# A fused LayerNorm, attention and quantized-matmul kernel: the first stage reordered, and the other key slots moved by one block

## What was changed

Statistics and root of a block are taken one block ahead of its normalization, and the epsilon goes into the root as its bias. `xn_tm` has three half-block buffers instead of two, `xnt_o` two pair buffers instead of three. The projection of heads 0 and 1 (in pieces of 256 columns), K, V and the transposes of V are jobs that are laid between the groups of transposes of later blocks; those of the last step follow the last block. The weight loads wait for the first loads of x. The second panel of Wq is loaded in the first stage. Slot 8+i holds chrono block 2i-1 (i = 0: block 15, which is biased out) on half 0 and 2i on half 1; before it was 2i+1 on half 0. Only the own diagonal blocks are masked. The reciprocals and the normalization of the previous unit stand between the masks by tile distance.

```diff
 def chrono_k(half, kb):
-    return 2 * kb + half if kb < 8 else 2 * (kb - 8) + 1 - half
+    return 2 * kb + half if kb < 8 else (2 * (kb - 8) - 1 + half) % NT
...
-                diag = kb % 8 - 4 * r
+                diag = kb - 4 * r
...
+        stage_jobs = {
+            1: [("q", 0, 0)],
+            2: [("kv", 0), ("q", 0, 1), ("vt", 0)],
+            3: [("kv", 1), ("vt", 1), ("kv", 2), ("vt", 2)],
+            4: [("kv", 3), ("vt", 3), ("q", 0, 2)],
+            5: [("kv", 4), ("vt", 4), ("q", 0, 3)],
+            6: [("kv", 5), ("vt", 5), ("q", 1, 0)],
+            7: [("kv", 6), ("vt", 6), ("q", 1, 1)],
+            8: [("kv", 7), ("q", 1, 2), ("vt", 7), ("q", 1, 3)],
+        }
...
         def gpsimd_program(e):
+            e.wait_ge(sem["xld0"], 16)
+            e.dma_start(out=ring[0][:], in_=panel_source(0)).then_inc(sem["ring0"], 16)
+            e.wait_ge(sem["xld1"], 16)
             e.dma_start(out=wkv[:], in_=wkv_d).then_inc(sem["wkv"], 16)
             e.dma_start(out=masks[:], in_=masks_d).then_inc(sem["masks"], 16)
-            e.dma_start(out=ring[0][:], in_=panel_source(0)).then_inc(sem["ring0"], 16)
+            e.wait_ge(sem["xld2"], 2 * 16)
+            e.dma_start(out=ring[1][:], in_=panel_source(1)).then_inc(sem["ring1"], 16)
...
         def vector_program(e):
+            for t in range(2):
+                statistics(t)
+                inverse_deviation(t)
+                if t == 0:
+                    apply(0)
+            for t in range(2, NT):
+                statistics(t)
+                apply(t - 1)
+                inverse_deviation(t)
+            apply(NT - 1)
...
+                done = 0 if u >= 1 else 5
+                for t in masked:
+                    while done < min(t["T"] - unit["first"] - LAG, 5):
+                        if done < 4:
+                            reciprocal_part(u - 1, done)
+                        else:
+                            normalize(u - 1)
+                        done += 1
+                    mask_tile(t)
...
         def scalar_program(e):
+            root(0)
+            root(1)
             for t in range(NT):
-                e.wait_ge(sem["var"], t + 1)
-                e.activation(lnmv[:, 2:3], lnmv[:, 1:2], AF.Sqrt).then_inc(sem["std"], 1)
+                if t + 1 < NT and t >= 1:
+                    root(t + 1)
                 for g in range(4):
...
+                    stage_evacs(t, g)
+            for g in range(8):
+                stage_evacs(NT + g // 4, g % 4)
...
         def tensor_program(e):
             for t in range(NT):
-                x_transpose(t)
-                if t % 2 == 0 and t >= 2:
-                    v_transpose(t // 2 - 1)
-                if t % 2 == 1:
-                    kv_project(t // 2)
-            v_transpose(7)
+                for g in range(4):
+                    x_transpose(t, g)
+                    stage_matmuls(t, g)
+            for g in range(8):
+                stage_matmuls(NT + g // 4, g % 4)
...
-            q_matmuls(0, range(64))
-            q_matmuls(1, range(64))
```

More of the change, by code:

```diff
@@ L137, in build_bias, with build_masks @@
     return out.astype(np.float32)
[L140 to L143, removed]
+def build_masks():
+    return np.triu(np.ones((128, 128), dtype=np.float32))
 SEMS = ("xld0", "xld1", "xld2", "bias", "masks", "ident", "wkv", "ring0", "ring1", "ring2", "ring3", "ring4",
         "xt0", "xt1", "sc0", "sc1", "sc2", "out0", "out1",
-        "ones", "bn", "var", "std", "rcp", "xn", "xtr", "xev", "kvmm", "kvev", "vtr", "vtev",
-        "qmm", "qev", "smm", "exp", "mask", "av", "rec", "norm", "deq", "fmm", "omm", "oev")
+        "ones", "eps", "bn", "std", "rcp", "xn", "xtr", "xev", "kvmm", "kvev", "vtr", "vtev",
+        "q0mm", "q0ev", "qmm", "qev", "smm", "exp", "mask", "av", "rec", "norm", "deq", "fmm", "omm", "oev")
 def build_nc():
@@ L162, in build_nc @@
     ident_d = nc.dram_tensor("ident", [128, 128], F32, kind="ExternalInput").ap()
-    masks_d = nc.dram_tensor("masks", [128, 256], F32, kind="ExternalInput").ap()
+    masks_d = nc.dram_tensor("masks", [128, 128], F32, kind="ExternalInput").ap()
     bias_d = nc.dram_tensor("bias", [128, NSEG], F32, kind="ExternalInput").ap()
@@ L175, in build_nc @@
         ones = en(nc.sbuf_tensor("ones_s", [128, 128], BF16))
-        masks = en(nc.sbuf_tensor("masks_s", [128, 256], BF16))
+        masks = en(nc.sbuf_tensor("masks_s", [128, 128], BF16))
         bias = en(nc.sbuf_tensor("bias_s", [128, NSEG], F32))
         scl = en(nc.sbuf_tensor("scl", [128, 3 * 128], F32))
-        ring = [en(nc.sbuf_tensor("ring0_s", [128, D], BF16))]
+        ring = [en(nc.sbuf_tensor(f"ring{i}_s", [128, D], BF16)) for i in range(2)]
         st1 = ExitStack()
         en1 = st1.enter_context
-        xnt_o = en1(nc.sbuf_tensor("xnt_o", [128, 3 * 32 * 256], BF16))
+        en1(nc.sbuf_tensor("qat01", [128, 2 * 1024], BF16))
+        xn_tm = en1(nc.sbuf_tensor("xn_tm", [128, 3 * 2048], BF16))
+        xnt_o = en1(nc.sbuf_tensor("xnt_o", [128, 2 * 32 * 256], BF16))
         wkv = en1(nc.sbuf_tensor("wkv_s", [128, 2 * D], BF16))
         xblk = en1(nc.sbuf_tensor("xblk", [128, 3 * D], F32))
-        xn_tm = en1(nc.sbuf_tensor("xn_tm", [128, 2 * 2048], BF16))
         vtmp = en1(nc.sbuf_tensor("vtmp", [128, 256], BF16))
-        lnst = en1(nc.sbuf_tensor("lnst", [128, 48], F32))
-        lnag = en1(nc.sbuf_tensor("lnag", [128, 2], F32))
-        lnmv = en1(nc.sbuf_tensor("lnmv", [128, 4], F32))
+        lnst = en1(nc.sbuf_tensor("lnst", [128, 2 * 48], F32))
+        lnag = en1(nc.sbuf_tensor("lnag", [128, 4], F32))
+        lnsd = en1(nc.sbuf_tensor("lnsd", [128, 4], F32))
+        eps = en1(nc.sbuf_tensor("eps_s", [128, 1], F32))
         psA_tr = en1(nc.psum_tensor("psA_tr", [128, 2048], BF16))
@@ L197, in build_nc @@
         qat = en(nc.sbuf_tensor("qat", [128, NH * 1024], BF16))
-        ring += [en(nc.sbuf_tensor(f"ring{i}_s", [128, D], BF16)) for i in range(1, RING)]
+        ring += [en(nc.sbuf_tensor(f"ring{i}_s", [128, D], BF16)) for i in range(2, RING)]
         st2 = ExitStack()
@@ L220, in ring_landed, with job_matmuls, stage_share @@
             return sem[f"ring{n % RING}"], (n // RING + 1) * 16
+        stage_jobs = {
[8 rows of a table added]
+        }
+        def job_matmuls(job):
+            return {"kv": 64, "q": 32, "vt": 2}[job[0]]
+        def stage_share(t, g):
+            jobs = stage_jobs.get(t // 2, [])
+            total = sum(job_matmuls(j) for j in jobs)
+            k = t % 2 * 4 + g
+            lo, hi = total * k // 8, total * (k + 1) // 8
+            share, at = [], 0
+            for j in jobs:
+                n = job_matmuls(j)
+                a, b = max(lo - at, 0), min(hi - at, n)
+                if j[0] == "vt":
+                    if lo <= at < hi:
+                        share.append((j, 0, n))
+                elif a < b:
+                    share.append((j, a, b))
+                at += n
+            return share
+        q0_jobs = [j for w in sorted(stage_jobs) for j in stage_jobs[w] if j[0] == "q"]
         def sync_program(e):
@@ L255, in gpsimd_program @@
         def gpsimd_program(e):
+            e.memset(eps[:], 1e-5).then_inc(sem["eps"], 1)
             e.memset(ones[:], 1.0).then_inc(sem["ones"], 1)
             e.dma_start(out=ident[:], in_=ident_d).then_inc(sem["ident"], 16)
+            e.wait_ge(sem["xld0"], 16)
+            e.dma_start(out=ring[0][:], in_=panel_source(0)).then_inc(sem["ring0"], 16)
+            e.wait_ge(sem["xld1"], 16)
             e.dma_start(out=wkv[:], in_=wkv_d).then_inc(sem["wkv"], 16)
             e.dma_start(out=masks[:], in_=masks_d).then_inc(sem["masks"], 16)
-            e.dma_start(out=ring[0][:], in_=panel_source(0)).then_inc(sem["ring0"], 16)
+            e.wait_ge(sem["xld2"], 2 * 16)
+            e.dma_start(out=ring[1][:], in_=panel_source(1)).then_inc(sem["ring1"], 16)
             e.wait_ge(sem["xn"], 32)
-            for n in range(1, 96):
+            for n in range(2, 96):
                 if n >= RING:
                     m = n - RING
-                    if m < 32:
-                        e.wait_ge(sem["qmm"], 2 * (m + 1))
+                    if m < 2:
+                        e.wait_ge(sem["q0mm"], 4 * (m + 1))
+                    elif m < 32:
+                        e.wait_ge(sem["qmm"], 2 * (m - 1))
                     elif m % 2 == 0:
@@ L275, in vector_program, with statistics @@
         def vector_program(e):
-            for t in range(NT):
-                b3 = t % 3
+            def statistics(t):
+                b3, b2 = t % 3, t % 2
                 e.wait_ge(sem[f"xld{b3}"], (t // 3 + 1) * 16)
-                if t >= 1:
-                    e.wait_ge(sem["xn"], 2 * t)
+                if t >= 2:
+                    e.wait_ge(sem["rcp"], t - 1)
                 for c in range(8):
-                    ins = e.bn_stats(lnst[:, c * 6:(c + 1) * 6],
```

(117 more changed lines are left out.)

32 lines of the change are left out of this document (16 added, 16 removed).

## What the kernel has to compute

```python
xn  = (x - mean(x)) / sqrt(var(x) + 1e-5)            # per token
q   = xn @ Wq                                        # 32 heads of 128
k,v = split(xn @ Wkv)                                # one K and one V head of 128
s   = q @ k.T / sqrt(128) + slope[h] * (kpos - qpos) # keys at or before the query only
att = softmax(s) @ v @ Wo
ffn = xn @ ((w_q - 128) * scales).T                  # scales per 32 inputs
out = x + att + ffn
```

## The kernel as it stood

| What | Before |
|---|---|
| time, median of 3 runs | 1892.8 us |
| the profiled execution: its time / its span on the slowest core | 1890.85 us / 1888.9 us |
| busy over the span: TensorE, VectorE, ScalarE | 1758.3, 673.6, 511.1 us |
| TensorE busy from 50 to 75 us and from 175 to 200 us, of 25 | 14.44, 13.96 us |
| granted TensorE clock in these two stretches | 0.59, 0.80 |
| granted clock from 225 us on | 0.97 to 1.00 |
| VectorE busy from 125 to 150 us, of 25 | 16.39 us |
| DMA busy share: 25 to 50 us, 125 to 150 us | 0.99, 0.44 |
| TensorE idle before weighted sums, for masked tiles | 11.8 us |
| first score of the attention, about | 259 us |

### One profiled run, no edit

One profiled execution on the slowest core, in us unless ns is written; L12 is line 12 of the kernel. 1 busy time (PEld: TensorE's weight loads), 2 busy tenths in 40 slices (PEclk: granted clock), 3 DMA queues, 4 the chain that ended last, 5 costly groups with the idle time before them and its releaser, 6 DMA issues.

```text
span 1888.9 us, 26551 instructions; the slowest of 8 cores (1885.9 to 1888.9 us)
## 1 busy us (share of the span) xinstructions
PE 1758.3 (93%) x9447; PEld 892.8 (47%) x9447; DVE 673.6 (36%) x1152; ACT 511.1 (27%) x1017; POOL 52.8 (3%) x104
## 2 busy tenths in 40 slices
PE   3455699999999999999989999999999999999999
PEld 2444545555555545445534444444444444444444
DVE  4666325555444444444463112212212221221220
ACT  2333235556655555555560000000000000000000
POOL 0000000000000000000000000000000000000000
PEclk9777799999999999999999999999999999999999
DMA  9634442232222211222213565555556556555640
GB/s 234 228 151 168 74 87 57 53 61 46 46 45 46 45 35 34 46 45 46 45 23 71 111 136 115 100 128 117 109 116 132 117 99 130 115 109 118 128 100 23
DMA packets 30651, 174.20 MB, mean 92 GB/s; under 512 B 3520, under 2 KB 7744, under 8 KB 16064
## 3 DMA queue, kind: packets, MB, share of 16 engines
q0 software_dynamic: 14256, 102.87, 31.9%
q1 hardware_dynamic: 16272, 69.65, 10.0%
HBM read 258.58 MB, written 16.78 MB: 146 GB/s over the span
## 4 chain that ended last, share of the span: by engine, by line
PE 89%; DVE 4%; ACT 2%; DMA 2%; issue 2%; DVEq 0%; ACTq 0%; SPq 0%
PE ps_o L551 23%; PE ps_o L560 23%; PE ps_q L493 23%; PE ps_av L522 5%; PE ps_sum L522 5%; PE ps_sc L506 5%; DMA xblk<-x 2%; DVE lnst L282 2%; PE psA_k L461 2%; PE psA_v L461 1%; DVE xn_tm L297 1%; ACT expb L416 1%; PE psA_tr L446 1%; ACT xnt_o L393 1%; ACT xnt L393 0%
## 5 line engine op out<-in xcount | busy, mean ns | idle before, releaser
L493 PE MATMUL ps_q<-xnt,ring_s 128*128 128x512 bf16 x2048 | 550.5, 379 | 0.7 <-ACT vt L378 0.7
L416 ACT ACTIVATE expb<-ps_sc,bias_s 128x128 bf16<-128x128 f32 (+3 forms) x847 | 404.8, 495 | 293.0 <-PE ps_sc L506 285.9
L560 PE MATMUL ps_o<-qat,ring_s 128*128 128x512 bf16 x2048 | 447.2, 379 | 0.0
L551 PE MATMUL ps_o<-xnt,ring_s 128*128 128x512 bf16 x2048 | 447.2, 379 | 0.0
L551 PEld LDWEIGHTS ps_o<-xnt,ring_s 128*128 128x128 bf16 x2048 | 200.6, 98 | 241.2
L560 PEld LDWEIGHTS ps_o<-qat,ring_s 128*128 128x128 bf16 x2048 | 200.1, 98 | 241.9
L361 DVE TENSOR_TENSOR outst<-ps_o,xt_s 128x512 f32<-128x512 f32 x64 | 41.2, 686 | 709.8 <-PE ps_o L560 709.8
L493 PEld LDWEIGHTS ps_q<-xnt,ring_s 128*128 128x128 bf16 x2048 | 194.0, 98 | 153.0 <-issue 0.9
L307 DVE RECIPROCAL recb<-ps_sum 128x128 f32<-128x128 f32 x256 | 231.6, 933 | 46.4 <-PE ps_sum L522 46.4
L320 DVE TENSOR_TENSOR expb<-expb,masks_s 128x128 bf16<-128x128 bf16 x512 | 109.0, 214 | 366.6 <-ACT expb L416 362.8
L522 PE MATMUL ps_av<-expb,vt 128*128 128x128 bf16 (+3 forms) x775 | 219.5, 296 | 12.2 <-DVE expb L320 11.8
(11 more groups left out here) (35 smaller groups left out, 309.0 us busy)
## 6 DMA issues: line engine op xcount, KB each, us to landing
xblk<-x SPq DMA_DIRECT2D x16, 2048.0 KB, 10.3
ring_s<-wq POOLq DMA_DIRECT2D x32, 1024.0 KB, 9.0
ring_s<-wqi POOLq DMA_DIRECT2D x32, 1024.0 KB, 11.5
ring_s<-wo POOLq DMA_DIRECT2D x32, 1024.0 KB, 8.9
xt_s<-xt SPq DMA_DIRECT2D x32, 512.0 KB, 12.0
out<-outst SPq DMA_DIRECT2D x32, 512.0 KB, 11.5
wkv_s<-wkv POOLq DMA_DIRECT2D x1, 2048.0 KB, 32.5
scl<-scales SPq DMA_DIRECT2D x32, 64.0 KB, 11.2
```

Source lines behind the costliest of these rows:

```text
L416: ins = e.activation(expb[:, T % ESLOTS * 512 + a * 128:T % ESLOTS * 512 + b * 128], ps_sc[:, T % 2 * 512 + a * 128:T % 2 * 512 + b * 128] ...
L493: ins = e.matmul(ps_q[:, c * 512:(c + 1) * 512], ring[h % RING][:, dt * 128:(dt + 1) * 128], xnt[:, dt * 1024 + c * 512:dt * 1024 + (c + 1 ...
L551: ins = e.matmul(ps_o[:, p0 + c * 512:p0 + (c + 1) * 512], ring[nf % RING][:, dt * 128:(dt + 1) * 128], xnt[:, dt * 1024 + c * 512:dt * 10 ...
L560: ins = e.matmul(ps_o[:, p0 + c * 512:p0 + (c + 1) * 512], ring[no % RING][:, h * 128:(h + 1) * 128], qat[:, h * 1024 + c * 512:h * 1024 + ...
```

## Expected

Until 259 us a loop of waits, no engine, was taken to bound the kernel; loads of x would then pace it. Sum: 1892.8 - 65 (first stage) - 13 (slots) - 5 (masks) = 1810 us, range 1790 to 1834.

## Timing with the edit

New time over old: 0.9547, so faster.

The changed kernel takes 1812.93 us (median of four runs, 1812.45 to 1813.41). The kernel before took 1902.73 us in the same comparison (median of four, 1891.38 to 1930.04), a ratio of 0.9547 with a 95% interval of 0.9473 to 0.9621. So the change gives 77 to 80 us. The profiled spans say the same: 1888.9 us before, 1811.5 us after, 77.4 us less.

A forecast was written before the change was run, and what follows sets the result against it.

The forecast's parts named there:

- Heads 0 and 1 in the stage's idle time: First stage: the two heads' projection, 27.8 us, leaves the path, as part of the 65 us by which attention starts earlier.
- What paces a block: First stage: the load of x, issued one block period ahead and landing in 9.2 us, sets 9.6 us per block.
- The start: Start of first stage: block 1 of x, landing only at 52.8 us behind the weights, comes earlier; block 5 about 62 us.
- The tail: End of first stage: after block 15's normalization at 173 us, transposes and the last 128 job matmuls take about 20 us.
- The moved slots: Attention: the new slots drop 13 tiles and 83 block pairs, three times 128 columns at 54 ns each, 13 us.
- The waits for masks: Attention: half of the masks go, saving perhaps 5 of the 11.8 us waited for them.
- TensorE at half clock: First stage, the slower case: 29 us a pair, attention starts at 262 us, and with more waits for exponentials 1896 us.
- the loop of waits: First stage until 259 us: normalize, transpose, project K and V, evacuate, then the next root; 25.6 us a pair of blocks.

## Looking back

### Why the prediction was right, point by point

The kernel went from 1891 us in undisturbed runs (1902.73 is the median of all four in the comparison) to 1812.93 us. Forecast were 1810 us, with a range of 1790 to 1834: 65 us less for the first stage, 13 for the moved slots, 5 for the masks. Measured are 55, 13.6 and 9.

**The main cause.** In the kernel before, the root that a block's normalization needs stood on ScalarE behind the evacuations of K and V, and these behind the transposes and 64 matmuls of TensorE: VectorE waited 49.3 us for roots between 60 and 205 us, and a block took 12.8 us from block 3 to block 15. After the change it waits 10.2 us, and a block takes 9.4. That is 41 of the 77 us of the spans. With statistics, root and normalization put back in one go, the root back behind the copies of the block before, and the other jobs left between the transposes, a block takes 11.6 us and the kernel 23 us more; so about 27 of the 41 us come from taking statistics and root one block ahead. The remaining 15 us are found by subtraction and no run isolates them: K and V laid beside the transposes, less what the jobs of heads 0 and 1 cost in the same loop.

**Heads 0 and 1 in the stage's idle time.** The step was: their 27.8 us leave the path. It held for two thirds of them: put back behind the stage they cost 18.5 us. 7.0 us of them stand behind the last block in any case, and without them in the stage block 15 comes 1.3 us earlier. From block 15's statistics to the first score it took 52.0 us before and takes 39.1 after, 12.9 us less; with the heads behind, 58.6.

**What paces a block.** The step was: a load has one block period, takes 9.2 us, more than VectorE's 8.4, hence 9.6 us a block. This failed as a mechanism for the later blocks. From 60 us on, only blocks 5 to 7 waited for loads on the slowest core (8.2 us in all; after 100 us no core waited more than 1.5). From block 11 to block 15 the statistics start at 130.94, 140.04, 147.87, 157.00 and 164.83 us, 8.5 us apart on average: 7.8 us of VectorE's own work and, every second block, 1.1 us for a root. The loads took 8.4 us at the median and were hardly waited for, because periods of 7.8 and 9.1 us alternate: each load had 7.8 us of work and one wait for a root, 9.1 us in all, between its issue and its use. The margin is thin: with the jobs of heads 0 and 1 taken out the waits for roots up to block 15 shrank by 3.5 us and those for loads grew by 2.2. The forecast pace came near the measured 9.4 us because other losses took its place, which was luck: the loads of blocks 5 to 7, and the two K and V projections laid into one step (blocks 6 and 7), in which VectorE waited 6.8 us for two roots while TensorE needed until 123 us, a part of it at a granted clock of 0.76 (100 to 110 us).

**The start.** The step was: block 1 landed only at 52.8 us behind the weights, and will land earlier. It was a misreading. The chain gives a load by its tile, not by its block; this was block 3, and blocks 1 and 2 had begun at 25.34 and 38.59 us. With the weights issued first again, the changed kernel takes 1812.0 us, the same. The start is worth nothing; block 3 begins at 52.97 and 52.42 us. The rows of the DMA agree: from 25 to 50 us its share is 0.99 before and 1.00 after, at 252 and 237 GB/s, so another order of the same loads had no idle time to use. Block 5 came at 70.6 us, not 62.

**The tail.** About 20 us were forecast from the end of block 15's normalization to the first score, for its transposes and the last 128 job matmuls; it is 27 (176.9 to 203.9 us). TensorE was still 3.2 us busy with block 14's jobs, and half of that step's jobs stand between block 15's transposes (180.1 to 189.1 us). The first stage gave 55 us where 65 were forecast: the normalization of block 15 ended 4 us later than forecast, and the tail was 7 us longer.

**The moved slots.** The step was: 83 block pairs at three times 54 ns, 13 us. This holds: the attention up to the last projection matmul takes 695.8 us with the slots alone put back and 682.2 us as changed, 13.6 us. By the Trainium skill, TensorE: Matmul & The Clock Gate, "Wait — 56ns, not 53.3ns?", back-to-back matmuls start 55.6 ns apart at 128 columns and 215.7 at 512, warm. The trace agrees: 217 ns at 512 (27.80 us for 128), and 56 ns at 128 (0.45 us for eight transposes).

**The waits for masks.** The step was: half of the masks go, perhaps 5 of the 11.8 us. Beyond the columns the attention gave 9 us (22.5 less 13.6), of which the waits before weighted sums show 6.8 (11.8 to 5.0 us); where the other 2 went is open. Most of the 9 came by another part of the change. The new order of reciprocals, dequantization and masks gives 7.2 us: with the old slots and all masks the attention shrank from 741.7 to 734.5 us. Before, masks stood twice behind a dequantization of 4.4 us, and TensorE waited 3.35 and 3.36 us; after, once, 3.58 us. The 256 masks themselves are worth 1 to 3 us; with them kept and multiplied by ones the kernel took 1816.24 us. The order was in the diff and was given no term. The attention gave 22.5 us where 18 were forecast, which made good part of the 10 us missing in the first stage.

**TensorE at half clock**, the way to a slower kernel (1896 us, by 29 us a pair), did not come. From 125 us on the granted clock is 1.00 with TensorE busy 21.8 of 25 us, where it was 0.66 to 0.80 with 14 of 25 before. By the Trainium skill, TensorE: Matmul & The Clock Gate, "What's actually happening", the throttled state is the default and activity releases it; the trace agrees, as with the heads' jobs taken out the clock was 0.81 from 125 to 150 us. In the changed kernel TensorE was idle from 94.8 to 99.0 us and its clock from 100 to 105 us was near the lower of its two levels, at full speed again from 105 us:

```profile
100.00:105.00 5.00, 5.00 (x30) 3.77 (x29) 4.83 (x10) 1.67 (x2) 0.00 (x0) 0.52 0.70 256
105.00:110.00 5.00, 5.00 (x56) 4.59 (x54) 2.78 (x3) 2.19 (x3) 0.00 (x0) 1.00 0.55 197
```

So the total was right because the loop of waits was read rightly, and as close as it was by luck: a start that gained nothing and a tail too short left the first stage 10 us short, and an order of VectorE's work that was not priced gave 7 us.

### What to carry to other kernels

When an engine that paces a stage waits for a tiny result of another engine, look for what stands ahead of that result in the other's order; here VectorE waited 49 us for roots of 0.2 us each, and taking them one block ahead was worth more (23 us) than filling idle time with 28 us of matmuls (18.5 us). A row of the chain names a tile and not which of its uses it is: match a load to its block on the engine's timeline before pricing it. Every reordering in a diff gets its own term, also where it looks like bookkeeping: a long instruction ahead of short ones that another engine waits for can cost nearly its length, here 3.4 us for 4.4.

### What the runs showed of the hardware

- The two cores of a pair do not get their loads at the same time. In the changed kernel the even cores reach the first score at 202.3 to 203.9 us and the odd ones at 198.3 to 199.2; in other runs the order in a pair is reversed. It grows in the stretch in which weights and x are loaded together: block 3 starts at 52.42 us on core 0 and at 51.01 on core 1, block 7 at 92.14 us on core 0 and at 88.20 on core 1. The Trainium skill, HBM Reference, "Specifications (TRN2)", says that the two cores of a domain share its bandwidth, which fits; that this is why one is ahead by 4 to 5 us no run shows. In the kernel before, the spread of the first score was 255.7 to 258.8 us.
- A load of x (2 MB) takes 8.4 us at the median from 75 to 200 us, and 13.5 us (78.5 to 92.0) beside a 1 MB panel, which itself takes 16.6 us; the median of all 32 panels of Wq, most of them loaded without x beside them, is 8.1.
- With all eight cores in dense matmuls, the granted clock from 925 to 1811 us was 1.00 on the two cores looked at, and the mean over the whole span 0.989 to 0.995 on all eight.
- Early in a trace the row of the granted clock and the pace of the matmuls can differ. From 60 to 65 us of the changed kernel the row says 1.00, while four matmuls of 256 columns take 0.86 us (60.06 to 60.92 us), 215 ns each, which is the pace of the lower level; at 106.89 us, 1.00 goes with sixteen of them in 1.75 us, 109 ns each. So the 0.93 of the stretch from 50 to 75 us says more than the matmuls there got.
